# Expert numbers packed five to a word, taken out by register arithmetic on TensorE

## What was changed

VectorE no longer multiplies the expert numbers by 1024 in the table. It packs the numbers of five consecutive tiles, each below 16, in one whole number to the base 16, the first tile lowest, and writes 16 such words. TensorE loads a word for every five tiles, after the second tile of the five before, and computes each tile's column from it with a division, a remainder and a multiplication, written as expressions over the register. Python's names in the loop below unroll; the expressions are evaluated by TensorE's sequencer.

```diff
+WORD = 5
+WORDS = NX // WORD
...
             def expert_table():
-                rl(ts(etab_f[:, :], etab_f[:, :], float(E1 - 1), float(D), ALU.min, ALU.mult))
-                dve.tensor_copy(etab[:, :], etab_f[:, :]).then_inc(etab_ready, 1)
+                rl(ts(etab_f[:, :], etab_f[:, :], float(E1 - 1), None, ALU.min))
+                of_word = etab_f[:, :].rearrange("p (w k) -> p w k", k=WORD)
+                packed = rt[0:1, 3, 0, 0:WORDS]
+                rl(dve.tensor_copy(packed, of_word[:, :, WORD - 1]))
+                for k in range(WORD - 2, -1, -1):
+                    rl(dve.scalar_tensor_tensor(out=packed, in0=packed, scalar=float(E1), in1=of_word[:, :, k],
+                                                op0=ALU.mult, op1=ALU.add))
+                dve.tensor_copy(etab[:, 0:WORDS], packed).then_inc(etab_ready, 1)
...
-            def expert_of(s):
-                return nc.values_load(etab[0:1, s:s + 1], engines=[mybir.EngineType.PE], min_val=0,
-                                      max_val=(E1 - 1) * D,
-                                      skip_runtime_bounds_check_because="VectorE bounds every entry to 15 * D")
+            def experts_of(n):
+                return nc.values_load(etab[0:1, n:n + 1], engines=[mybir.EngineType.PE], min_val=0,
+                                      max_val=E1 ** WORD - 1,
+                                      skip_runtime_bounds_check_because="VectorE packs entries of at most 15")
+
+            def column_of(word, s):
+                return within(word // E1 ** (s % WORD) % E1, 0, E1 - 1) * D
...
-            ahead = [expert_of(0), expert_of(1)]
+            word = experts_of(0)
             for s in range(NX):
-                expert(s, ahead.pop(0))
-                if s + 2 < NX:
-                    ahead.append(expert_of(s + 2))
+                expert(s, column_of(word, s))
+                if s % WORD == WORD - 1 and s + 1 < NX:
+                    word = coming
                 for t, n in mixed(s):
                     base_part(t, n)
                 if s % 2 == 0 and s + 2 < NX:
                     turn_hw(s // 2 + 1)
+                if s % WORD == 1 and s + WORD < NX:
+                    coming = experts_of(s // WORD + 1)
```

## What the kernel has to compute

```python
base_out = jnp.einsum('bsi,oi->bso', x, base_w) + base_b
res_hidden = jnp.einsum('bsi,ri->bsr', x, A)
logits = jnp.einsum('bsi,ei->bse', x, router_w)
probs = jax.nn.softmax(logits, axis=-1)
topw, topi = jax.lax.top_k(probs, TOP_K)
topw = topw / (jnp.sum(topw, axis=-1, keepdims=True) + 1e-06)
combine = jnp.sum(jax.nn.one_hot(topi, num_experts, dtype=x.dtype) * topw[..., None], axis=-2)
delta = jnp.einsum('bse,bsr,eor->bso', combine, res_hidden, B)
return base_out + delta * SCALING
```

## Baseline

| | before |
|---|---|
| Time, median of 3 runs | 1096.02 us (1095.88 to 1102.93) |
| Profiled execution, span | 1096.3 us |
| TensorE products, busy | 1073.9 us (98%) |
| TensorE weight loads, busy | 916.5 us (84%) |
| VectorE, busy | 671.4 us (61%) |
| ScalarE, busy | 500.0 us (46%) |
| TensorE, share of the chain that ended last | 81% |
| Mean granted clock of TensorE | 0.996 of full speed |

### Profiler output for the unedited kernel

One profiled execution on the slowest core, in us unless ns is written; L12 is line 12 of the kernel. 1 busy time (PEld: TensorE's weight loads), 2 busy tenths in 40 slices (PEclk: granted clock), 3 DMA queues, 4 the chain that ended last, 5 costly groups with the idle time before them and its releaser, 6 DMA issues.

```text
span 1096.3 us, 21631 instructions
## 1 busy us (share of the span) xinstructions
PE 1073.9 (98%) x5844; PEld 916.5 (84%) x5845; DVE 671.4 (61%) x1231; ACT 500.0 (46%) x1021; POOL 221.3 (20%) x354
## 2 busy tenths in 40 slices
PE   8999999999998999999999999999999999999997
PEld 7999888888887888888888888877777888888887
DVE  5878833845738457564546597655555467666766
ACT  1122123835738356564546652145555435344544
POOL 2211010201102011110111000265553322222220
PEclk9999999999999999999999999999999999999999
DMA  8698583773938549573676352289999999999995
GB/s 308 240 335 313 208 335 102 243 267 115 364 133 266 216 161 315 197 270 112 236 252 212 100 146 89 88 309 349 355 349 353 338 399 363 340 359 336 330 344 200
DMA packets 126125, 283.57 MB, mean 259 GB/s; under 512 B 28146, under 2 KB 35570, under 8 KB 124146
## 3 DMA queue, kind: packets, MB, share of 16 engines
q1 hardware_dynamic: 96592, 180.59, 46.6%
q0 software_dynamic: 29216, 102.25, 26.3%
q10 hardware_dynamic: 258, 0.01, 0.0%
HBM read 181.50 MB, written 101.29 MB: 258 GB/s over the span
## 4 chain that ended last, share of the span: by engine, by line
PE 81%; DMA 6%; SPq 4%; DVE 3%; issue 2%; ACT 2%; DVEq 0%; ACTq 0%
PE psum L1566 18%; PE psum L1568 17%; PE psum L1567 17%; PE psum L1577 5%; PE psum L1694 4%; DMA xp<-act_scratch 3%; PE psum L1815 3%; PE psum L1816 3%; PE psum L1686 3%; PE psum L1712 2%; PE psum L1714 2%; SPq L548 2%; PE psum L1695 2%; PE psum L1824 1%; DMA xg<-xT 1%
## 5 line engine op out<-in xcount | busy, mean ns | idle before, releaser
L1566 PE MATMUL psum<-base_hi,xp_hi 128*128 128x512 f32 (+3 forms) x520 | 204.0, 392 | 2.7 <-DVE xp_lo L1280 2.7
L1567 PE MATMUL psum<-base_lo,xp_hi 128*128 128x512 f32 (+3 forms) x520 | 198.4, 381 | 0.0
L1568 PE MATMUL psum<-base_hi,xp_lo 128*128 128x512 f32 (+3 forms) x520 | 198.3, 381 | 0.0
L1566 PE MATMUL psum<-w,xp_hi 128*128 128x512 f32 x448 | 181.2, 404 | 0.1
L1568 PE MATMUL psum<-w,xp_lo 128*128 128x512 f32 x448 | 176.9, 395 | 0.0
L1567 PE MATMUL psum<-w,xp_hi 128*128 128x512 f32 x448 | 176.6, 394 | 0.0
L699 POOL DMA_DIRECT2D raw<-w1T x112 | 59.1, 528 | 413.9 <-DVE w L1144 392.5
L1144 DVE TENSOR_TENSOR w<-raw,w 128x1024 fp32r<-128x1024 f32 x112 | 131.9, 1219 | 11.4 <-issue 5.3
L877 ACT ACTIVATE xp_hi<-xp 128x256 fp32r<-128x256 f32 x124 | 50.6, 415 | 154.1 <-PE psum L1568 137.7
L1566 PEld LDWEIGHTS psum<-base_hi,xp_hi 128*128 128x128 f32 x520 | 97.8, 188 | 25.8 <-DVE xp_lo L1280 4.8
L1568 PEld LDWEIGHTS psum<-base_hi,xp_lo 128*128 128x128 f32 x520 | 97.8, 188 | 18.2
(11 more groups left out here) (293 smaller groups left out, 1958.3 us busy)
## 6 DMA issues: line engine op xcount, KB each, us to landing
raw<-w1T POOLq DMA_DIRECT2D x120, 512.0 KB, 6.7
delta_scratch<-dl SPq DMA_DIRECT2D x80, 512.0 KB, 4.1
xp<-act_scratch SPq DMA_DIRECT2D x74, 256.0 KB, 3.1
act_scratch<-yT SPq DMA_DIRECT2D x72, 256.0 KB, 2.5
act_scratch<-x1g SPq DMA_DIRECT2D x16, 1024.0 KB, 5.4
x1t<-act_scratch SPq DMA_DIRECT2D x64, 256.0 KB, 4.8
out<-x1t SPq DMA_DIRECT2D x62, 256.0 KB, 5.2
xg<-xT SPq DMA_DIRECT2D x15, 1024.0 KB, 8.9
```

The source lines that it names most:

```text
L1566: mm(out, a_hi, b_hi, start=start, stop=False, skip_group_check=True)
L1567: mm(out, a_hi, b_lo, start=False, stop=False, skip_group_check=True)
L1568: return mm(out, a_lo, b_hi, start=False, stop=stop, skip_group_check=True)
```

## Timing with the edit

The kernel needs nearly the same time, 0.28% less.

The kernel takes 1093.15 us in the median (1091.04 to 1102.44, 20 runs) against 1097.26 us before (1093.91 to 1102.93, 20 runs). The medians lie 4.1 us apart; the ratio, which is that of the means (1094.18 against 1097.21 us), is 0.9972, interval 0.9959 to 0.9986: about 3 us faster, 0.28%. It is within 1%, inside the predicted range, and clear of the noise.

What follows compares the result with a forecast made beforehand. TensorE was taken to bound the slot tile stage: 40 pairs of tiles 136 us of about 142, 3.7 of the 6 over being waits, about 2.5 issue. It predicted no change: 1095.0 us, range 1091 to 1101.

Steps and rivals of the forecast that it cites:

- within 1%: Whole kernel: the time stays within 1% of the time before, chance 0.85; faster by over 1% 0.03, slower 0.12.
- predicted range: Whole kernel: 1091 to 1101 us around a predicted 1095.0 us, called no change.
- TensorE limits the stage, and the change can only recover what issue costs it.: Slot tile stage, 712 to 856 us: TensorE busy 45.92 of 48, 48.87 of 50, 45.49 of 46 us.
- The loads run 3 us ahead, so nearly all of them are hidden.: Slot tile stage: 80 loads of 628 ns, 50 us in sum, first at 709.6 us, 3 us before the first expert product.
- 3.7 of the 6 us over the products' own time are waits for VectorE's data and a buffer, which the change doesn't touch.: Slot tile stage: about 142 us against 136 of products; 3.7 us set aside, about 2.5 left for issue.
- The gain is 2.5 us at most, likely 1 to 1.5.: Slot tile stage: 64 fewer loads give back at most 2.5 us, the time left for issue in all its forms.
- The register steps fit in what the loads set free.: TensorE's sequencer: some 1.7 us per tile, 0.63 freed in four tiles of five; shift, mask and multiply should fit.
- The feared writing-out for each product: Register steps written anew for each product outgrow what loads freed; 0.3 us for each of 80 tiles, ending at 1120 us.
- The packing is off the path.: Before the table's first use at 709.6 us: five small VectorE steps at 0.2 us pitch, about 1.1 us, 1.96 idle behind.

## Review

### Why the prediction was right in the time and wrong in where it came from

The main cause: TensorE's sequencer takes its instructions one after the other, and a load of an expert number from the table into a register holds it for 0.30 to 1.41 us, while it runs only about 0.5 us ahead of the products in this stage (the median over the 160 address steps, from a step's start to that of its product). A long load behind the expert products leaves TensorE without the base product that comes next: in all 20 waits in front of base products the weight load starts 0.03 to 0.14 us behind the end of a load. With 16 loads instead of 80, set behind the base products, the stage went from 142.1 to 137.1 us and the kernel to 0.9972 of its time. With packing and arithmetic kept and a load for each tile put back in the old place, the kernel took 1097.21 us, ratio 1.0006 (interval 0.9994 to 1.0019): to within that, the gain was the loads' alone.

- **TensorE limits the stage, and the change can only recover what issue costs it.** Right. TensorE was busy for 140 of 144 us, and what came back is idle time: 3.2 us of the first 98 before, 0.06 after.
- **The loads run 3 us ahead, so nearly all of them are hidden.** Wrong. The first load, at 709.6 us, does stand 3 us before the first expert product at 712.62, but that lead is lost at once: the first address step stands 0.3 us before its product, and those of a tile in the middle of the stage at 777.3 and 777.9 us, with its products at 777.76 and 778.22. By the program the sequencer is held back there, as each half of a tile waits for an accumulator to be copied out, and for split hidden rows: VectorE's copy ends at 777.82, and the second address step follows at 777.86. I had read one row at the edge of the stage as if it held for all 80 tiles. The load that follows, at 778.0 us, finds products up to 778.68; it lasted 1.37 us, and the next weight load came at 779.39. How much a longer lead would give wasn't tried.
- **3.7 of the 6 us over the products' own time are waits for VectorE's data and a buffer, which the change doesn't touch.** Wrong, and this is the step that made the gain too small. 2.7 us of them were put down by the profile to `xp_lo`, the low part of the base product's input, written by VectorE. That tile had been ready for half a microsecond when the product went on, and a load had ended at that very moment. All five of those waits stand right behind the end of a load of 1.33 to 1.41 us, and after the change all five are gone. The 1.0 us for the buffer was rightly left out: such a wait, 0.7 us, stands after the change too. A profile that knows only semaphores names the last one to change; it couldn't name an instruction of the sequencer itself.
- **The gain is 2.5 us at most, likely 1 to 1.5.** Too small, for the reason above: about 3.1 us by the ratio, 5.0 us of the stage in the two profiled executions. The interval of the ratio, 1.5 to 4.5 us, doesn't exclude 2.5; the stage does, and 2.5 with the 2.7 that were set aside makes 5.2. The predicted 1095.0 us, measured 1093.15, was held by the range, and "within 1%" was the right side; but the range reached 5 us below the 1096.02 us known then, so that a gain of nothing and one of 4 us would both have been held. That part was luck.
- **The register steps fit in what the loads set free.** Right. They grew from 44 to 79 ns in the median, 160 of them: some 6 us of sequencer time against 64 loads at the median of 628 ns, 40 us. The feared writing-out for each product didn't come: it is one instruction for each half, as before.
- **The packing is off the path.** Right. The table is written at 705.34 us, the first word is loaded at 708.7, and no product waits for it. The VectorE steps, at the 0.2 us pitch that was forecast:

```profile
704.09 0.18 DVE L1396 TENSOR_SCALAR etab_f<-etab_f 1x80 f32<-1x80 f32 x1
704.30 0.16 DVE L1399 COPY rt<-etab_f 1x16 f32<-1x16 f32 x1
704.50 0.80 DVE L1401 SCALAR_TENSOR_TENSOR rt<-rt,etab_f 1x16 f32<-1x16 f32 x4
705.34 0.17 DVE L1403 CAST etab<-rt 1x16 int32<-1x16 f32 x1
```

How the rows of a load are to be read: a load's row covers its execution, 1374 ns at 778.0 us, and the weight load behind it in the program, at 779.39, starts only when it has ended. The Trainium skill, "Perfetto Trace Analysis", section "Per-engine timelines", says of instructions that only the sequencer executes that the profile shows their execution alone, without the wait for a semaphore, and that the next is fetched only after it; the rows here agree, if the load is one of these.

The fewer loads and the better place each give about 2 us alone; how far the two add up stays open, as the intervals of some 1.5 us to either side overlap. With the 80 loads only moved behind the base products the kernel took 1094.91 us, ratio 0.9981; with 16 loads in the old place 1094.88 us, ratio 0.9979. The place doesn't do away with the wait: a load of 1.5 us behind the base products holds up the next expert product instead. And the price of a load isn't a fixed one: with every load made twice, the kernel took 1106.07 us, ratio 1.0076, or 8.3 us for 80 more loads.

### What to carry to other kernels

In this kernel a register load in TensorE's own instruction stream was hidden only by the work that the sequencer has already handed out. Measure that lead in the middle of the stage, by the register steps' start against their products', not at its first tile. Set such a load where the engine has the most handed-out work still to do, and make fewer of them: here arithmetic on a register of 79 ns replaced a load of 628. Where a wait is put down to a tile that was ready well before, look for the sequencer's own instructions that end at the moment the engine goes on.

### What the runs showed of the hardware that wasn't expected

The same load of one number lasts from 0.30 to 1.77 us (the longest with the packing kept and a load for each tile put back). While the transfers were light (DMA share 0.21 from 708 to 714 us) the loads took about 0.30 us; in the stage of the kernel before, at a share of 0.88 to 0.94, most took 0.4 to 0.9. Most of the longest stand behind the fetch of the next base tile, which comes every 28 to 30 us (queue of the fetch, start and duration of its issue; then loads of the kernel before in narrow windows):

```profile
716.66 0.43 SPq L523 DMA_DIRECT2D xp<-act_scratch  x1
746.54 0.43 SPq L523 DMA_DIRECT2D xp<-act_scratch  x1
774.84 0.46 SPq L523 DMA_DIRECT2D xp<-act_scratch  x1
```

```profile
L1805 PEldq TENSOR_LOAD <-etab x1: 1190/1190/1190, 717.7 to 717.7; - x1
L1805 PEldq TENSOR_LOAD <-etab x1: 1341/1341/1341, 719.8 to 719.8; - x1
L1805 PEldq TENSOR_LOAD <-etab x1: 1413/1413/1413, 749.6 to 749.6; - x1
```

These loads start 1.0 to 3.2 us after such a fetch was issued, as does the one of 1374 ns at 778.0. Of the nine loads over 1.1 us in the kernel before, seven start 0.9 to 3.2 us behind such a fetch; one of 1.17 us starts 5.0 us behind it and one of 1.19 us 15.4 us. That the transfers cause it is only argued: it was not tried by itself. With every load made twice in a row the median of the 160 loads was 323 ns at a DMA share of 0.85 to 0.91, which doesn't fit a delay that every load would meet alike.
